# Self-attention: row-maximum products issued between the other matrix work of a slot, and divided among slots by estimated slot length

### What is the reference?

```python
# layer 0
att = jnp.einsum('bhtd,bhsd->bhts', q, k) * scale
att = jax.nn.softmax(att, axis=-1)
y = jnp.einsum('bhts,bhsd->bhtd', att, v)
y = y.transpose(0, 2, 1, 3).reshape(B, T, C)
return _binlinear(y, Wp, bp)
# layer 1
gmask, lmask = _masks(S)          # diff < 0;  (diff < 0) | (diff > 64)
ctx_g = _attend(q[:, :4], k[:, :4], v[:, :4], gmask)
ctx_l = _attend(q[:, 4:], k[:, 4:], v[:, 4:], lmask)
...
x = x + _L0_attn_ref(_layernorm(x, axis=-1), ...)
...
x = x + _L1_attn_ref(_layernorm(x, axis=-1), ...)
```

### What does the change do?

The slot's maximum products are no longer all issued beside its main products. `pieces_of_slot` lists estimated durations of the parts of a slot: 0.45 us for the main products, 1.07 for each weighing, 0.45 to 1.35 for each transpose or projection. `tops_by` turns the share of the slot's estimate that has passed into a count of maximum products; the first part of them goes beside the main products as before, and after each further part `next_tops` issues the next ones alone (`scores_alone`). The waits and signals of a maximum product are moved into `maximum_scores` and are unchanged. `max_stream` now sets each slot's due share by the sum of `span` (the slot's estimate, 1.3 us at least), where it used equal shares per slot. VectorE and the other engines run the same operations; VectorE's order of maxima within the stream follows the new slots.

```diff
--- before.py
+++ after.py
@@ -211,7 +211,7 @@
     return src.rearrange("p (n w) -> p n w", w=stride)[:, :n, 0:width]
 
 
-def max_stream(max_slots, k_all, k_first, lead, nb, cost, beside):
+def max_stream(max_slots, k_all, k_first, lead, nb, cost, beside, span):
 
 
     out = []
@@ -222,11 +222,12 @@
         t0 = b * k_all + (half * k_first) - lead
         t1, t0 = t0, (t0 - k_first if half else t0 - (k_all - k_first))
         total = sum(cost(s) for s in heads) + sum(beside(t) for t in range(t0, t1))
-        spent, free = 0.0, [t0, t0]
+        spent, passed, whole = 0.0, 0.0, sum(span(t) for t in range(t0, t1))
         for t in range(t0, t1):
             par = (t + 1) % 2
             spent += beside(t)
-            due = total * (t + 1 - t0) / (t1 - t0)
+            passed += span(t)
+            due = total * passed / whole
             while side[par] and (t >= t1 - 2 or spent + cost(side[par][0]) / 2 <= due):
                 spent += cost(side[par][0])
                 out.append((t, n, side[par].pop(0)))
@@ -347,7 +348,16 @@
 
         def max_cost(slot):
             return sum(piece.n / 960 + (0.07 if binary else 0.25) for piece in slot[1])
-        stream = max_stream(max_slots, K, KA, LEAD, nb, max_cost, vector_beside)
+
+        TAILS = (("TO", 0.45), ("V", 0.9 if binary else 1.35), ("XT", 0.45), ("QK", 0.9 if binary else 1.35), ("YT", 0.45), ("OUT", 0.9 if binary else 1.35))
+
+        def pieces_of_slot(t):
+
+            return [0.45] + [1.07 for _ in weigh_at(t)] + [took for kind, took in TAILS for _ in due(t, kind)]
+
+        def span(t):
+            return max(1.3, sum(pieces_of_slot(t)))
+        stream = max_stream(max_slots, K, KA, LEAD, nb, max_cost, vector_beside, span)
         START = min(place["STATS"])
         END = (nb - 1) * K + max(place["OUT"]) + 1
         CONST = 4
@@ -898,6 +908,19 @@
                                         qs[rows, (n // 2) % 2, h // 2, piece.idx * P:(piece.idx + 1) * P],
                                         ks[rows, (n // 2) % 2, h // 2, piece.lo:piece.lo + piece.n], start=True, stop=True)
 
+            def maximum_scores(i, first, piece):
+                if first == 0:
+                    if i >= 2:
+                        pe.wait_ge(mx_read, i - 1)
+                    elif binary:
+                        pe.wait_ge(alpha_ready, 1)
+                    n = stream[i][1]
+                    if n % 2 == 0 and (i == 0 or stream[i - 1][1] != n):
+                        pe.wait_ge(stacked, 16 * 12 * (n // 2 + 1))
+                last = max_piece(i, piece)
+                if first + 1 == len(stream[i][2][1]):
+                    last.then_inc(mxs_ready, 1)
+
             def scores(t, i0, i1):
 
                 mains, tops = [], [(i, x, piece) for i in range(i0, i1) for x, piece in enumerate(stream[i][2][1])]
@@ -917,18 +940,12 @@
                         if x + 1 == len(mains):
                             last.then_inc(st_ready, 1)
                     if x < len(tops):
-                        i, first, piece = tops[x]
-                        if first == 0:
-                            if i >= 2:
-                                pe.wait_ge(mx_read, i - 1)
-                            elif binary:
-                                pe.wait_ge(alpha_ready, 1)
-                            n = stream[i][1]
-                            if n % 2 == 0 and (i == 0 or stream[i - 1][1] != n):
-                                pe.wait_ge(stacked, 16 * 12 * (n // 2 + 1))
-                        last = max_piece(i, piece)
-                        if first + 1 == len(stream[i][2][1]):
-                            last.then_inc(mxs_ready, 1)
+                        maximum_scores(*tops[x])
+
+            def scores_alone(i0, i1):
+                for i in range(i0, i1):
+                    for first, piece in enumerate(stream[i][2][1]):
+                        maximum_scores(i, first, piece)
 
             def weigh(b, u, half):
                 g, slots = units[u]
@@ -954,28 +971,49 @@
                     last.then_inc(av_done, 1)
             pool_masks = [sum(1 for k in range(n) if not by_vector(k)) for n in range(K + 1)]
 
+            def tops_by(t, first, count, piece):
+
+                pieces = pieces_of_slot(t)
+                passed = sum(pieces[:piece + 1]) / sum(pieces)
+                return first + (count if piece + 1 == len(pieces) else min(count, max(1, round(count * passed - 0.01))))
+
             i = 0
             for t in range(START, END):
-                i0 = i
+                first, piece = i, 0
                 while i < len(stream) and stream[i][0] == t:
                     i += 1
-                scores(t, i0, i)
+                count, issued = i - first, tops_by(t, first, i - first, 0)
+                scores(t, first, issued)
+
+                def next_tops():
+                    nonlocal piece, issued
+                    piece += 1
+                    until = tops_by(t, first, count, piece)
+                    scores_alone(issued, until)
+                    issued = until
                 for b, u, half in weigh_at(t):
                     weigh(b, u, half)
+                    next_tops()
                 for b, j in due(t, "TO"):
                     transpose_outputs(b, j)
+                    next_tops()
                 for b, half in due(t, "V"):
                     if binary and b == 0 and half == 0:
                         sums_out()
                     project_values(b, half)
+                    next_tops()
                 for b, c in due(t, "XT"):
                     transpose_x(b, c)
+                    next_tops()
                 for b, m in due(t, "QK"):
                     queries_keys(b, m)
+                    next_tops()
                 for b, c in due(t, "YT"):
                     transpose_y(b, c)
+                    next_tops()
                 for b, half in due(t, "OUT"):
                     output(b, half)
+                    next_tops()
                 for b, half in due(t, "MT"):
                     transpose_max(b, half)
 
```

### What does the profiler show before the change?

One profiled execution on the slowest core, in us unless ns is written; L12 is line 12 of the kernel. 1 busy time (PEld: TensorE's weight loads), 2 busy tenths in 40 slices (PEclk: granted clock), 3 DMA queues, 4 the chain that ended last, 5 costly groups with the idle time before them and its releaser, 6 DMA issues. The chain is left out here.

```text
span 2143.4 us, 36053 instructions
## 1 busy us (share of the span) xinstructions
PE 1688.7 (79%) x12334; PEld 859.7 (40%) x12350; DVE 1316.8 (61%) x3599; ACT 1118.9 (52%) x1534; POOL 979.4 (46%) x987
## 2 busy tenths in 40 slices
PE   4888888888688887477777776577747779999997
PEld 2122222222245455123333333344424446666664
DVE  2666777777157897246666664455448865555555
ACT  2366676676445796245555554255446634444442
POOL 3144554541347630456777766255327751212222
PEclk8588999999789999669999988699968889999999
DMA  5331334330040000333333320322224432222216
GB/s 102 65 58 36 62 65 65 61 50 1 5 122 1 1 1 5 52 53 51 54 53 53 58 41 11 84 53 58 47 88 133 132 126 54 61 62 62 58 41 245
DMA packets 114435, 130.26 MB, mean 61 GB/s; under 512 B 22108, under 2 KB 98908, under 8 KB 114108
## 3 DMA queue, kind: packets, MB, share of 16 engines
q1 hardware_dynamic: 107780, 109.74, 25.0%
q0 software_dynamic: 6480, 18.23, 2.2%
HBM read 79.25 MB, written 47.55 MB: 59 GB/s over the span
## 5 line engine op out<-in xcount | busy, mean ns | idle before, releaser
L653 ACT ACTIVATE at_pexp<-ps 128x1024 f32<-128x1024 f32 (+3 forms) x480 | 385.8, 826 | 194.3 <-PE ps L890 193.1
L714 DVE TENSOR_REDUCE at_mx<-ps 128x1 f32<-128x512 f32 x512 | 324.2, 684 | 146.9 <-PE ps L897 144.9
L897 PE MATMUL ps<-at_ks,at_qs 48*128 48x512 f16 (+3 forms) x1024 | 288.7, 357 | 91.6 <-DVE at_mx L714 42.4
L161 PE MATMUL ps<-mo_wall,mo_xt 128*128 x1704 | 301.5, 327 | 1.0 <-DVE mo_xt L2540 0.5
L890 PE MATMUL ps<-at_qs,at_ks 50*128 50x512 f16 (+4 forms) x1024 | 249.7, 341 | 27.7 <-DMA at_qs<-at_mhl 23.1
L950 PE MATMUL ps<-at_pexp,at_vaug 128*32 128x512 f32 (+4 forms) x2048 | 223.4, 529 | 13.9 <-issue 11.2
L161 PEld LDWEIGHTS ps<-mo_wall,mo_xt 128*128 128x128 f16 x1704 | 161.2, 98 | 94.6 <-issue 3.5
L2304 POOL DMA_INDIRECT mo_yd<-mo_xn,mo_idu x71 | 68.1, 959 | 275.8 <-DVE mo_xn L2561 267.0
L716 DVE CUSTOM_DVE_ANT_0 at_junk<-ps,at_lmask 128x192 bf16<-128x192 f32 x384 | 115.5, 353 | 78.7 <-PE ps L897 77.5
L897 PEld LDWEIGHTS ps<-at_ks,at_qs 48*128 48x128 f16 x1024 | 75.6, 98 | 206.1 <-DVE at_mx L714 122.6
L2364 ACT ACTIVATE mo_sg<-ps 128x512 f32<-128x512 f32 x71 | 42.4, 597 | 186.9 <-PE ps L161 186.9
(11 more groups left out here) (396 smaller groups left out, 3853.2 us busy)
## 6 DMA issues: line engine op xcount, KB each, us to landing
at_qs<-at_scratch SPq DMA_DIRECT2D x96, 128.0 KB, 7.2
at_ks<-at_scratch SPq DMA_DIRECT2D x96, 128.0 KB, 7.8
mo_xw<-mo_xs SPq DMA_DIRECT2D x71, 136.0 KB, 2.4
at_scratch<-at_qkh SPq DMA_DIRECT2D x64, 128.0 KB, 1.8
at_scratch<-at_qkl SPq DMA_DIRECT2D x64, 128.0 KB, 1.8
mo_wall<-mo_yd SPq DMA_DIRECT2D x16, 512.0 KB, 10.8
x_qs<-x_queries SPq DMA_DIRECT2D x48, 128.0 KB
mo_stage<-in_m_gate SPq DMA_DIRECT2D x9, 512.0 KB, 3.9
```

The source lines that it names most:

```text
L161: last = nc.tensor.matmul(out, lhs, rhs, start=(n == 0), stop=(n == len(terms) - 1))
L653: last = act.activation(columns(pexp[:, U % 2, hh], at, n, stride, width), columns(banks(r, ST[S % 2], 2), at, n, stride, width), ACT.Exp, ...
L714: last = ve.reduce_max(out, score, AX.X)
L897: return nc.tensor.matmul(banks(r, MX[i % 2])[:, piece.at:piece.at + piece.n], qs[rows, (n // 2) % 2, h // 2, piece.idx * P:(piece.idx + 1 ...
```

### How long did it take before?

| | us |
|---|---|
| median of three runs | 2140.16 |
| span of the profiled execution | 2143.4 |
| TensorE matmuls (PE) busy | 1688.7 (79%) |
| VectorE (DVE) busy | 1316.8 (61%) |
| ScalarE (ACT) busy | 1118.9 (52%) |
| GpSimd (POOL) busy | 979.4 (46%) |
| layer 0: first and last maximum on VectorE (L714) start at | 49.5 and 535.1 |
| layer 1: first and last maximum on VectorE (L716) start at | 897.5 and 1304.8 |
| L714, 512 maxima of 128x512: busy, idle just before them | 324.2, 146.9 |
| L897, 1024 maximum products: busy, idle just before them | 288.7, 91.6 |
| L890, 1024 main products: busy, idle just before them | 249.7, 27.7 |
| L950, weighing, 2048 records: busy, idle just before them | 223.4, 13.9 |

### What was expected?

No engine was taken as full in the self-attentions: TensorE and VectorE wait for each other in turn. Gains of 30 us in layer 0 and 10 us in layer 1 led to a forecast of 2100 us, range 2062 to 2145.

### Did it help?

The edit cost 0.79% of the run time.

The changed kernel takes 2161.4 us (median of 18 runs, 2143.43 to 2173.51) against 2143.06 us of the kernel before (18 runs, 2134.45 to 2147.57): ratio 1.0079, 95% interval 1.0059 to 1.0099. It is slower by 0.8%. The profiled execution after has a span of 2159.6 us, that of before 2143.4 us.

The account below looks back on a forecast made before the run.

Parts of the forecast that it names:

- What the waits were worth: Layer 0 maxima: two slots held to VectorE's pace take 2.84 us, unhindered 0.9; most of 1.9 us in every 7.75 removable.
- the starvation that the forecast meant to end: VectorE idles 84.9 us for maximum products in 360 us of layer 0, 1.22 us of it in one long slot.
- The price of a lone product: Layer 0: 0.2 to 0.39 us each, about four of eight alone, so 0.8 to 1.6 us added in 7.75 us.
- The forecast's reason for a small gain there: Layer 1: main products also wait 18.6 us for the DMA bringing maxima, a chain that shorter slots don't shorten; gain 10 us.
- The other side: Lone products and later maxima, delaying VectorE's shared-bank reads and the DMA chain, outweigh removed waits: 2165 us; slower by over 0.5%: 0.14.

### Why was the prediction wrong?

The forecast was 2100 us, faster, with 30 us from layer 0 and 10 from layer 1; the kernel became slower by 0.8%, 2161.4 us. The main cause: maximum products that ran beside main products at almost no cost, on the other half of the array's rows, now run alone, and their columns lie on TensorE's path. With most of the lone products cut from up to 512 columns to 32 (143 in layer 0, 124 in layer 1; VectorE then reads what an earlier product left) and the order kept, the kernel took 2127.1 us, 34 us less and 0.8% under the kernel before; with 192 of layer 1 cut and none of layer 0 it took 2147.3 us.

- **What the waits were worth was the step that failed most.** The forecast took a stretch of 2.84 us for two slots, in which TensorE goes at VectorE's pace, set 0.9 us against it, and called most of the other 1.9 us removable. At 1.9 us in every 7.75 us that is at most 15 us of a 60 us batch (a batch is one of the eight inputs). But the change with its lone products cut brought a layer-0 batch only from 59.6 us to 57.7 us at full clock, 1.9 us a batch. The cut products still hold the next instruction up by 0.04 to 0.12 us, 1 to 3 us for the 24 of a batch by estimate, so the new order is worth some 3 to 5 us a batch, a third of those 15 at most. The waits by total of the kernel before, whole trace, had pointed that way (TensorE's idle time before the maximum products, L897, for VectorE's reads; layer 0, then layer 1):

```profile
PE ps L897 <- DVE at_mx L714: 42.4, 119, 0.9
...
PE ps L897 <- DVE at_mx L716: 28.0, 45, 2.1
```

  That is 5.3 us a batch in layer 0, a third of what was taken for removable. It is a low count, as the ends of matmuls are modelled. After the change these waits are

```profile
PE ps L907 <- DVE at_mx L724: 25.8, 77, 0.8
...
PE ps L907 <- DVE at_mx L726: 20.7, 34, 1.1
```

  so 24 us are gone in both layers together, 2.1 us a batch in layer 0. VectorE's own waiting for products in 360 us of layer 0 went from 84.9 to 87.6 us: the starvation that the forecast meant to end is still there.

- **The price of a lone product was seen, and set against a gain that wasn't there.** A product that runs alone was put at 0.2 to 0.39 us, four of every eight alone, 0.8 to 1.6 us on four slots, 6 to 12 us on a batch. Measured, 24 of 64 products of a layer-0 batch come after another part, and cutting them saves 3.1 us, 0.13 us each; with the 1 to 3 us that the cut ones still cost, the price is some 4 to 6 us. That is the low end of the forecast at most, and still 1.2 us more than the order brings: 60.8 us a batch against 59.6 before, at full clock in both. By starts within 60 ns, some 360 of the 512 maximum products of layer 0 stood beside a main product before and some 195 after. What pairing is worth in the kernel before was measured by moving both products to the same rows: 2252.9 us, 105 us more than it took on the same chip, a part of it through a lower clock. The Trainium skill, on its page "TensorE: Matmul & The Clock Gate" (Part 3: Packing small matmuls — row/col tiling), has matmuls in different row strips of the array run concurrently. The trace agrees: where a main and a maximum product are issued together, as at 218.51 us of the changed kernel, they start in the same 10 ns.

- **Layer 1 was forecast to give 10 us and lost some 10.** With the change in layer 0 alone the kernel was 0.35% slower (0.06 to 0.63), with both 0.79% (0.59 to 0.99). The forecast's reason for a small gain there, the DMA that brings the maxima, is not what acted: TensorE's wait for it fell from 18.6 to 11.9 us. In layer 1, 29 of 64 products of a batch are alone, and with them TensorE stays at the half clock for longer, 150 us of the layer where it was 95. A batch of the changed kernel takes 49.1 us at full clock and 56.7 us at a mean clock of 0.76; before, it took 51.1 us at 0.90, and with the lone products cut it takes 51.2 us at 0.90. So the new order brings nothing that can be seen in layer 1 even without their columns, and the lone products cost there mostly through the clock, for which the forecast had no term. Why the lone columns bring longer half-clock stretches stays open: issuing them twice, which gives TensorE more to do, kept the mean clock of the layer at 0.81, where the change had 0.82, and cost another 26 us.

- **The other side had been named**: lone products and later maxima, which delay VectorE's reads of the shared bank and the DMA of the maxima, cost more than the removed waits, at 2165 us. Its first half is what happened. Of its second little is to be seen: the wait for that DMA fell, and TensorE's idle time for VectorE's reads of the shared bank, whole trace, rose by 4 us before the projections of layer 1 (before, then after),

```profile
PE ps L161 <- DVE X L775: 5.2, 11, 0.9
...
PE ps L161 <- DVE X L785: 9.4, 11, 1.3
```

  and not for the divided outputs (10.5 and 10.7 us before the next transposes). With the order kept and the lone products cut the kernel was faster than before, so the later maxima are not what made it slower.

- **Each half of the change is worse alone than both together.** Division by slot length alone took 2176.8 us: three or four products at the start of a long slot wait for two banks before the weighing can be issued (0.87 us in one slot), and TensorE's idle time for VectorE's reads in layer 0 rose from 42.4 to 50.6 us. Spreading alone took 2192.3 us. There only some 155 products of layer 0 start with a main product, where the whole change has some 195, though a few less are issued after another part (22 of 64 in a batch, by the code, not 24); why that costs more stays open.

### What carries over to other kernels?

Where two matmuls use different rows of the array and run at the same time, the second is nearly free only as long as it is issued beside the first; before moving it into a gap, price it at its full length and set that against the idle time of the same engine that the waits by total show, not against a stretch that merely looks slow in the timeline. A producer that is moved to where the consumer starves helps only if the producer's own engine has room there. Test such a change by cutting the moved work to almost nothing: that shows in one run, nearly, what the new order is worth and what the moved work costs. Compare stretches at the same clock.

### What did the runs show of the hardware that was not expected?

TensorE can stay at the half clock while it is busy nearly all the time. Ten microseconds in layer 1 of the changed kernel, and ten where it is less busy:

```profile
1120.00:1130.00 10.00, 9.55 (x64) 4.17 (x63) 6.01 (x26) 5.28 (x8) 3.63 (x3) 0.50 0.08 26
1200.00:1210.00 10.00, 6.96 (x81) 4.44 (x70) 5.56 (x33) 4.43 (x11) 9.67 (x9) 1.00 1.16 114
```

PE is busy 9.55 us of 10 at clock 0.50 (1.2 GHz), and 6.96 us of 10 at 1.00 (2.4 GHz). Part of the first is the half clock itself, which makes each matmul longer: the first stretch has 64 matmuls, the second 81. Busy time by itself did not lift the clock there. The time also varied more: 30 us between the 18 runs after, 13 us before.
